# Second value projection in another bank, identity multiplications on a waiting PE, and weights loaded by head groups, in the first stage of an eight-core decoder

## What was changed

There are three parts, all in `layer0_attention`.

1. `v1` of each group no longer goes through `pr0`/`pr1` but through `ot`. The order in which PE issues the work is the same. The bank turns for the others are dealt out again, now six uses for each group.
2. PE multiplies the identity by itself into `tp`, a result that nobody reads: 16 times before it waits for x, 4 times after the latent projection, and 2 and 4 times after the transposes of the latents.
3. The weights are loaded by groups of heads: first group of wq, wk, wqr and wv, the second group of these, wo of the first group, the two last groups of the four, and the rest of wo. The six small loads of tables and norm weights are issued by ScalarE ahead of its first activation, and no longer by SyncE.

```diff
--- before.py
+++ after.py
@@ -149,18 +149,27 @@
 
         PROJ = ("q0", "q1", "k0", "k1", "r", "v0", "v1")
         FIRST_HALF, SECOND_HALF = PROJ[:4], PROJ[4:]
-        fills = [f"c{b}" for b in range(B)] + [f"{p}g{g}" for g in range(NG) for p in PROJ]
+        in_ot = [f"v1g{g}" for g in range(NG)]
+        fills = [f"c{b}" for b in range(B)] + [f"{p}g{g}" for g in range(NG) for p in PROJ[:-1]]
         parts = lambda use: 4 if use[0] in "cr" else 1
         pr = [Bank(ctx, nc, f"pr{i}", [(f, parts(f)) for f in fills[i::2]]) for i in range(2)]
         proj_bank = {f: pr[n % 2] for n, f in enumerate(fills)}
         sc = [Bank(ctx, nc, f"sc{i}", [(f"d{i}", 2)] + [(f"s{u}", 1) for u in range(i, UNITS, 2)]) for i in range(2)]
         tp = Bank(ctx, nc, "tp", [(f"p{u}", 1) for u in range(UNITS)])
-        ot = Bank(ctx, nc, "ot", [(f"o{u}", 1) for u in range(UNITS)])
+        ot_uses = in_ot[:1]
+        for u in range(UNITS + 1):
+            if u % B and u // B + 1 < NG:
+                ot_uses.append(in_ot[u // B + 1])
+            if u >= 1:
+                ot_uses.append(f"o{u - 1}")
+        ot = Bank(ctx, nc, "ot", [(use, 1) for use in ot_uses])
+        proj_bank.update({use: ot for use in in_ot})
         y = [Bank(ctx, nc, f"y{b}", [("x", 1), ("y", 1)]) for b in range(B)]
         banks = [*pr, *sc, tp, ot, *y]
 
         x_in, wd_in, tables_in, norm_in = sem("x_loaded"), sem("wd_loaded"), sem("tables_loaded"), sem("norm_weights_loaded")
-        wq_in, wqr_in, wk_in, wv_in, wo_in = (sem(n + "_loaded") for n in ("wq", "wqr", "wk", "wv", "wo"))
+        first_in = {n: sem(n + "_first_group_loaded") for n in ("wq", "wk", "wqr", "wv", "wo")}
+        second_in, rest_in, wo_rest_in = sem("second_group_loaded"), sem("last_groups_loaded"), sem("wo_other_groups_loaded")
         made = sem("constants_made")
         sq_done = sem("latent_squares_summed")
         rms_ready = Steps(ctx, nc, "rms_steps", "eps rstd")
@@ -176,17 +185,28 @@
             g = u // B + 1
             return [f"{p}g{g}" for p in (SECOND_HALF if u % B else FIRST_HALF)] if g < NG else []
 
+        def weights(groups):
+
+            def columns(width):
+                return slice(groups.start * HG * width, groups.stop * HG * width)
+
+            heads = columns(1)
+            return [(wq[:, :, columns(DN)], dram["wq"][:, :, columns(DN)], "wq"), (wk[:, heads, :], dram["wk"][:, heads, :], "wk"),
+                    (wqr[:, :, columns(DR)], dram["wqr"][:, :, columns(DR)], "wqr"),
+                    (wv[:, columns(128)], dram["wv"][:, columns(128)], "wv")]
+
         @block.sync
         def _(sp):
             sp.dma_start(xin[:], dram["x"].rearrange("b p n -> p b n")).then_inc(x_in, 16)
             sp.dma_start(wd[:], dram["wd"]).then_inc(wd_in, 16)
-            for tile, name in ((cosk, "cosk"), (sink, "sink"), (cosq, "cosq"), (sinq, "sinq")):
-                sp.dma_start(tile[:], dram[name]).then_inc(tables_in, 16)
-            for tile, name in ((qnw, "qnw"), (kvnw, "kvnw")):
-                sp.dma_start(tile[:], dram[name]).then_inc(norm_in, 16)
-            for tile, name, loaded in ((wq, "wq", wq_in), (wk, "wk", wk_in), (wqr, "wqr", wqr_in), (wv, "wv", wv_in),
-                                       (wo, "wo0", wo_in)):
-                sp.dma_start(tile[:], dram[name]).then_inc(loaded, 16)
+            for tile, source, name in weights(slice(0, 1)):
+                sp.dma_start(tile, source).then_inc(first_in[name], 16)
+            for tile, source, name in weights(slice(1, 2)):
+                sp.dma_start(tile, source).then_inc(second_in, 16)
+            sp.dma_start(wo[:, 0:HG, :], dram["wo0"][:, 0:HG, :]).then_inc(first_in["wo"], 16)
+            for tile, source, name in weights(slice(2, NG)):
+                sp.dma_start(tile, source).then_inc(rest_in, 16)
+            sp.dma_start(wo[:, HG:H0, :], dram["wo0"][:, HG:H0, :]).then_inc(wo_rest_in, 16)
 
             for name in ("wkvx", "wqx", "bout"):
                 sp.dma_start(cross[name][:], dram[name]).then_inc(cross_in, 16)
@@ -195,36 +215,45 @@
 
         @block.tensor
         def _(pe):
+            def keep_busy(count):
+
+                for _ in range(count):
+                    pe.matmul(tp.t[:, 0:128], ident[:], ident[:], start=True, stop=True)
+
+            def weights_of(name, g):
+                if g == 0:
+                    pe.wait_ge(first_in[name], 16)
+                elif g == 1 and name == "wo":
+                    pe.wait_ge(wo_rest_in, 16)
+                elif g <= 2:
+                    pe.wait_ge(second_in if g == 1 else rest_in, 4 * 16)
+
             def project(use):
                 kind, g = use[:2], int(use[-1])
                 bank = proj_bank[use]
                 pe.wait_ge(bank.drained, bank.empty(0, use))
                 if kind[0] == "q":
-                    if use == "q0g0":
-                        pe.wait_ge(wq_in, 16)
+                    weights_of("wq", g)
                     for j in range(2):
                         n = (HG * g + 2 * int(kind[1]) + j) * DN
                         for c in range(2):
                             mm = pe.matmul(bank.t[:, j * B * T:(j + 1) * B * T], wq[:, c, n:n + DN],
                                            latT[:, c].rearrange("p b t -> p (b t)"), start=(c == 0), stop=(c == 1))
                 elif kind[0] == "k":
-                    if use == "k0g0":
-                        pe.wait_ge(wk_in, 16)
+                    weights_of("wk", g)
                     for j in range(2):
                         mm = pe.matmul(bank.t[:, j * B * T:(j + 1) * B * T], wk[:, HG * g + 2 * int(kind[1]) + j, :],
                                        kvT[:].rearrange("p b t -> p (b t)"), start=True, stop=True)
                 elif kind[0] == "r":
 
-                    if g == 0:
-                        pe.wait_ge(wqr_in, 16)
+                    weights_of("wqr", g)
                     for j in range(2):
                         n = (HG * g + 2 * j) * DR
                         for c in range(2):
                             mm = pe.matmul(bank.t[:, j * B * T:(j + 1) * B * T], wqr[:, c, n:n + 2 * DR],
                                            latT[:, c].rearrange("p b t -> p (b t)"), start=(c == 0), stop=(c == 1))
                 else:
-                    if use == "v0g0":
-                        pe.wait_ge(wv_in, 16)
+                    weights_of("wv", g)
                     mm = pe.matmul(bank.t[:], kvT[:, int(kind[1]), :], wv[:, g * D:(g + 1) * D], start=True, stop=True)
                 mm.then_inc(bank.filled, 1)
 
@@ -263,8 +292,8 @@
             def output(u):
                 g, b = divmod(u, B)
                 pe.wait_ge(ot.drained, ot.read(0, f"o{u}"))
+                weights_of("wo", g)
                 if g == 0:
-                    pe.wait_ge(wo_in, 16)
                     pe.wait_ge(y[b].drained, y[b].empty(0, "y"))
                 for j in range(HG):
                     h = HG * g + j
@@ -273,6 +302,7 @@
                     mm.then_inc(y[b].filled, 1)
 
             pe.wait_ge(made, 5)
+            keep_busy(16)
             pe.wait_ge(x_in, 16)
             for b in range(B):
                 pe.wait_ge(y[b].drained, y[b].empty(0, "x"))
@@ -286,6 +316,7 @@
                 for c in range(NC):
                     mm = pe.matmul(sc[b].t[:, 0:QR + KVR + DR], xT[:, c, b, :], wd[:, c, :], start=(c == 0), stop=(c == NC - 1))
                 mm.then_inc(sc[b].filled, 1)
+            keep_busy(4)
             for b in range(B):
 
                 bank = proj_bank[f"c{b}"]
@@ -296,6 +327,7 @@
                     pe.transpose(bank.t[0:QC, c * T:(c + 1) * T], lat[:, b, c * QC:(c + 1) * QC], ident[:])
                 pe.transpose(bank.t[:, 2 * T:3 * T], kvc[:, b, :], ident[:])
                 pe.transpose(bank.t[:, 3 * T:4 * T], kr[:, b, :], ident[:]).then_inc(bank.filled, 1)
+                keep_busy(2 + b * 2)
             for b in range(B):
                 pe.wait_ge(proj_bank[f"c{b}"].drained, proj_bank[f"c{b}"].read(0, f"c{b}"))
             for p in PROJ:
@@ -328,6 +360,10 @@
                 else:
                     act.activation(v[:, g % 2, int(kind[1]), :], bank.t[:], ACT.Copy).then_inc(bank.drained, 1)
 
+            for tile, name in ((cosk, "cosk"), (sink, "sink"), (cosq, "cosq"), (sinq, "sinq")):
+                act.dma_start(tile[:], dram[name]).then_inc(tables_in, 16)
+            for tile, name in ((qnw, "qnw"), (kvnw, "kvnw")):
+                act.dma_start(tile[:], dram[name]).then_inc(norm_in, 16)
             for b in range(B):
                 act.wait_ge(y[b].filled, y[b].full(0, "x"))
                 act.activation(xT[:, :, b, :], y[b].t[:].rearrange("p (c t) -> p c t", c=NC), ACT.Copy).then_inc(y[b].drained, 1)
```

## The computation

```python
def _L0_attn_ref(x, wq_down, q_norm_w, wq_up, wq_rope, wkv_down, kv_norm_w, wkv_up, wk_rope, wo):
    QR, KVR = (192, 128)
    DN, DR, DV = (128, 64, 128)
    qc = rms_norm(x @ wq_down, q_norm_w)
    q_nope = (qc @ wq_up).reshape(bs, seq_len, H, DN)
    q_pe = (qc @ wq_rope).reshape(bs, seq_len, H, DR)
    kvc = rms_norm(x @ wkv_down, kv_norm_w)
    kv = (kvc @ wkv_up).reshape(bs, seq_len, H, DN + DV)
    k_nope, v = (kv[..., :DN], kv[..., DN:])
    k_rope = (x @ wk_rope).reshape(bs, seq_len, 1, DR)
    q_pe = apply_rope(q_pe, cos, sin)
    k_rope = apply_rope(k_rope, cos, sin)
    k_rope = jnp.broadcast_to(k_rope, (bs, seq_len, H, DR))
    q = jnp.concatenate([q_nope, q_pe], axis=-1)
    k = jnp.concatenate([k_nope, k_rope], axis=-1)
    scores = jnp.einsum('bqhd,bkhd->bhqk', q, k) * scale
    probs = jax.nn.softmax(scores.astype(jnp.float32) + mask, axis=-1).astype(q.dtype)
    out = jnp.einsum('bhqk,bkhd->bqhd', probs, v).reshape(bs, seq_len, H * DV)
    return out @ wo
...
x = _layernorm(x + _L0_attn_ref(x, ...), axis=-1)
# then: layernorm(x + sublayer) for cross attention, a gated feed-forward,
# a second attention, a weighted-key-value recurrence and a quantized feed-forward
```

## Where the time went without the edit

| | |
|---|---|
| time, median of 3 runs | 499.31 us (499.28 to 500.78) |
| the profiled execution's own time | 496.33 us |
| its span (slowest of 8 cores) | 494.4 us (492.0 to 494.4) |
| mean granted TensorE clock of the cores | 0.864 to 0.878 |
| PE, VectorE, ScalarE, GpSimd busy in the span | 76%, 54%, 35%, 23% |
| 0 to 128 us of the span (about the first stage), PE busy | 106.8 us |
| 60 to 128 us, PE busy | 62.5 us |

### Profiler output for the unedited kernel

How to read it: one execution, slowest core, us unless ns; L and a number is a source line. 1 busy time by engine, 2 the same in 40 slices (tenths; PEclk the granted TensorE clock), 3 DMA queues, 4 the chain that set the end, 5 groups by cost and what they waited for, 6 DMA issues and landing times. The chain is left out here.

```text
span 494.4 us, 6450 instructions; the slowest of 8 cores (492.0 to 494.4 us)
## 1 busy us (share of the span) xinstructions
PE 375.1 (76%) x2320; PEld 226.5 (46%) x2320; DVE 267.4 (54%) x565; ACT 174.7 (35%) x472; POOL 116.0 (23%) x188
## 2 busy tenths in 40 slices
PE   4789798989699999999985899994297981003564
PEld 2458575756245444444442666652196640002231
DVE  0133324242368575577542337766817539997864
ACT  2312222223047566556541465511116602202430
POOL 1101111112124332424421133333510005521001
PEclk9879799999999999999998799989588986555959
DMA  8993000000099900000000983413900000000001
GB/s 204 240 370 134 1 1 0 1 0 1 0 297 300 322 40 2 1 0 1 1 0 5 302 310 98 131 30 90 309 11 2 1 0 0 1 0 0 0 1 42
DMA packets 7718, 40.20 MB, mean 81 GB/s; under 512 B 1844, under 2 KB 2632, under 8 KB 4808
## 3 DMA queue, kind: packets, MB, share of 16 engines
q1 hardware_dynamic: 7688, 39.79, 26.2%
HBM read 39.26 MB, written 0.53 MB: 80 GB/s over the span
## 5 line engine op out<-in xcount | busy, mean ns | idle before, releaser
L781 POOL TENSOR_SCALAR px<-px,xinv 128x512 f32<-128x512 f32 x64 | 43.1, 691 | 75.2 <-DVE xinv L702 75.2
L697 DVE TENSOR_REDUCE xmax<-xs 128x1 f32<-128x512 f32 x64 | 41.0, 683 | 26.9 <-PE xs L589 26.9
L647 ACT ACTIVATE px<-xs,xmax 128x512 f32<-128x512 f32 x64 | 43.6, 687 | 32.1 <-DVE xmax L697 32.1
L597 PEld LDWEIGHTS xt<-identf,px 128*128 128x128 f32 x256 | 28.5, 141 | 21.4 <-issue 19.4
L597 PE MATMUL xt<-identf,px 128*128 128x128 f32 x256 | 34.2, 275 | 3.8 <-ACT pT L641 3.4
L457 POOL TENSOR_SCALAR pa<-pa,ainv 128x128 f32<-128x128 f32 x32 | 11.3, 372 | 90.4 <-DVE ainv L434 90.4
L589 PE MATMUL xs<-kx,qx 64*128 64x512 f32 x128 | 31.8, 615 | 0.7 <-ACT qx L657 0.7
L612 PE MATMUL xo<-pT,vx 128*64 128x512 f32 x128 | 30.8, 604 | 0.9 <-DVE x L727 0.9
L271 PE MATMUL y<-wo,oaT 128*128 128x512 f32 x64 | 29.0, 596 | 0.8 <-DVE oaT L438 0.8
L361 ACT ACTIVATE pa<-pa,amax 128x128 f32<-128x128 f32 x32 | 12.4, 390 | 46.7 <-DVE amax L430 46.7
L1416 PE MATMUL bank<-identf,kT_no 128*128 128x128 f32 x8 | 2.2, 435 | 33.5 <-DVE kT_no L1772 33.5
(11 more groups left out here) (311 smaller groups left out, 816.5 us busy)
## 6 DMA issues: line engine op xcount, KB each, us to landing
d<-dram_d_in SPq DMA_DIRECT2D x2, 4096.0 KB, 29.0
w_rows<-dram_w_in SPq DMA_DIRECT2D x8, 1024.0 KB, 6.6
wo<-dram_wo_in SPq DMA_DIRECT2D x1, 4096.0 KB, 32.2
wk<-dram_wk_in SPq DMA_DIRECT2D x2, 1024.0 KB, 13.1
wv<-dram_wv_in SPq DMA_DIRECT2D x2, 1024.0 KB, 16.7
wq<-dram_wq_in SPq DMA_DIRECT2D x1, 1536.0 KB, 12.6
rows<-dram_rows_in SPq DMA_DIRECT2D x1, 1280.0 KB, 27.8
early_square<-dram_agg_in SPq DMA_DIRECT2D x1, 1024.0 KB, 5.6
```

The lines of the kernel that those rows point to most:

```text
L597: mm = pe.transpose(xt[e].t[:, m * 128:(m + 1) * 128], px[:, t % 4, e, m * 128:(m + 1) * 128], ident[:])
L647: act.activation(px[:, t % 4, e, :], bank.t[:], ACT.Exp, bias=xmax[:, t % 4, e:e + 1], accum_out=xsum[:, t % 4, e:e + 1]).then_inc(bank.dr ...
L697: dve.tensor_reduce(xmax[:, t % 4, e:e + 1], bank.t[:], X, ALU.max, negate=True).then_inc(x_max[e], 1)
L781: pool.tensor_scalar(tile, tile, xinv[:, t % 4, e:e + 1], 1.0, ALU.mult, ALU.mult).then_inc(x_norm[e], 1)
```

## A guess before measuring

It took the first 128 us to be bound by TensorE's in-order stream. Terms of 2.9 + 3.4 + 1.0 + 1.5 + 5 + 4.2 = 18 us, less 1.5 us, gave 482.8 us, 8 times in 10 between 479 and 489.

## Timing with the edit

The kernel now needs 2.9% less time.

The changed kernel takes 484.91 us in the median against 499.29 us before: a ratio of 0.9708 with a 95% interval of 0.967 to 0.9746, 14.4 us faster. The forecast was 482.8 us in a range of 479 to 489. Executions in which some cores of the chip ran some per cent longer at a lower clock are left out wherever spans of several executions are compared, and as only two of the seven times of the kernel before beside the last two experiments were free of this, 496.6 and 499.7 us, these two experiments are set beside the 499.5 us of the other four.

A forecast was written before the change was run, and what follows sets the result against it.

The forecast's parts named there:

- Its terms behind the first scores: Group 0 scores regain 1.5 us, group 1 loses wait and slow stretch, 5; groups 2 and 3 save bare waits, 4.2.
- The early term: Latent projection's 16 records, 8.34 us, would take 5.4 at full-speed cost: 2.9 us go.
- don't delay the transposes: Condition on the latent projection's 2.9 us: the 16 products ahead of x wake the engine without delaying the transposes.
- took off 1.5 us: Deduction of 1.5 us for idle products landing on the path or a clock that drops anyway in one place.
- the way to the other side: Early clock not raised, products delay x's transposes 3 us, wd lands later, new slow stretches: 502 us; chance of slower 0.03.
- Its terms of 18 us: Sum of all predicted gains on TensorE's path: 2.9 + 3.4 + 1.0 + 1.5 + 5 + 4.2 us.
- The query term: Group 0's query projections took 6.99 us, group 1's 3.62; identity products filling the gaps before them save 3.4 us.
- Loads don't bind: First stage: TensorE waits for no weight after 9.3 us; no gain sized.
- smaller first pieces land sooner: Weight loads: smaller first pieces arrive earlier; no size given.
- The later stages simply start earlier: After the first stage: all 18 us lie on TensorE's path, and later stages just start earlier.

The follow-up runs named there:

- the last two experiments: Kernel before with 8 identity products ahead of each v1, old bank kept: 493.2 us; changed kernel without the 16 products ahead of x: 487.12 us.
- the other four: Kernel before with only v1's bank moved, 487.05 us; only identity products, 497.2; only new loads, 500.77; changed kernel without any product, 488.91.

## Looking back

### Why the prediction was right, and where its terms were off

**The main cause is the bank of the second value projection, v1.** With v1 moved to the other bank and nothing else changed, the kernel took 487.05 for 499.51 us, 12.5 us less, and the first stage ended 12.4 us sooner of the changed kernel's 16.2 (means of the cores: 119.9 and 116.1 for 132.3 us). The products of the identity bring 5.3 us of the stage (121.4 us without them, 116.1 with them), and the new loads cost 1.5 (119.9 us with the bank alone, 121.4 with bank and loads). From the first scores to the stage's end the kernel before took 96.7 us, the changed one and the one with the bank alone 85.6 each: all of these 11.1 us are the bank's.

**It works in two ways, and each was measured.** With v1 left in its old bank and its 2.08 us of waiting filled with products of the identity, the wait stayed and the clock did not fall: the stage ended 5.1 us sooner, 4.1 us of it after the first scores. The wait itself with what hung on it is the other 7.0 us: from the start of v0, the first value projection, to that of v1 it was 3.1 us and is 0.9, which makes 6.7 us in three groups. The prediction had said just that, that a wait of 2.08 us costs itself and a stretch at a granted clock of 0.50 after it. Its terms behind the first scores, 1.5, 5 and 4.2 us, make 10.7 where 11.1 was measured.

**Which waits the clock fell behind, the prediction read from one core.** It took the first two groups' waits as followed by a slow stretch, 1.5 and 5 us, and those of the last two as bare, 4.2 us. That is so on core 7, from which it read, and on three others. On cores 1 and 4 it is the other way round, and on cores 2 and 6 three of the four waits are followed by one. The sum held all the same. Between the first scores and the stage's end the clock was low for 6.8 to 8.3 us on six cores and 13.7 us on cores 2 and 6. Filling the waits won 3.4 to 3.5 us there on the six and 6.1 us on the two, and the bank alone 10.3 to 10.5 and some 13 us.

**The early term was the one mis-sized: 2.9 us for the latent projection, of which 0.9 reached the path.** The query projections began at 20.0 us in the mean for 20.9. On the slowest core the projection did speed up as said, 5.43 for 8.34 us; in the mean of the cores it gained 2.3 us, 4.9 from the start of its first record to that of its last, for 7.2. But it also began 1.5 us later, at 10.0 for 8.5. The 16 products at the low clock occupied TensorE until 8.2 us on the slowest core, and x was transposed at 7.6 us in the mean for 5.5; with the products alone the projection began 0.5 us later, at 9.0. With the new loads alone, where wd lands later, it began 1.0 us later, at 9.6. The prediction had made the first of these a proviso ("don't delay the transposes") and took off 1.5 us for all such things in one sum, and it named the second only as the way to the other side. Its terms of 18 us stand against 16.2 in the stage; that the 1.5 us taken off nearly cover the difference is in part luck, as no row sized them. The products are still worth their place: without the first 16 the kernel took 487.1 us for 484.9, and the stage ended 2.2 us later; without any it took 488.9 us.

**The query term was read from a core with one of the longest slow stretches.** 6.99 us became 3.69, the 3.4 us that were forecast on that core; but between the start of the queries and the first scores the products alone brought 2.9 us in the mean of the cores, since the slow stretch had ended sooner on some: core 2 took 13.5 us between these marks and core 7 15.4. With bank and products it is 10.5 us on every core.

**"Loads don't bind" held, "smaller first pieces land sooner" did not help.** TensorE waited for no weight after the latent projection in the first stage, in either kernel. With only the loads changed the kernel took 500.8 us for 499.5, as the latent projection began 1.0 us later. This part of the change is a small loss, which the two others cover.

**"The later stages simply start earlier" held for the mean of the cores and not for the slowest.** With each core's stage ended 16.2 us sooner in the mean, the cores' mean span over all executions fell by 15.9 us, from 494.9 to 479.0, but the metric by 14.4: that is most of the 2 us between 482.8 and 484.9. The slowest core lay 3.7 us above the mean of the eight, for 2.7 before. In the profiled execution the span after the first stage was 360.6 to 361.6 us on all cores before; after, 360.5 to 361.0 on six cores, but 366.8 on core 1 and 366.3 on core 6. Nothing in the program differs between them; the granted clock was 0.50 for 123.9 us of this span on these two and for 103.7 to 110.4 us on the others. Two cores of the changed kernel at the start of the cross attention, first core 0 and then core 6, in their timelines:

```profile
117.36 2.04 PE L605 MATMUL pj<-cin,wkvx 128*128 128x512 f32 x2 [4.09 <-DVEq L728]
119.19 1.55 PE L607 MATMUL xt<-x,wqx 128*128 128x512 f32 x2
120.58 1.02 PE L609 MATMUL xt<-wkvx,cin 128*128 128x512 f32 x2
```

```profile
117.65 2.04 PE L605 MATMUL pj<-cin,wkvx 128*128 128x512 f32 x2 [4.09 <-DVEq L728]
119.48 1.91 PE L607 MATMUL xt<-x,wqx 128*128 128x512 f32 x2
121.19 1.92 PE L609 MATMUL xt<-wkvx,cin 128*128 128x512 f32 x2
```

After the same idle 4.09 us both run slowly, core 0 until the clock rises at 120.2 us and core 6 until it rises at 123.2. The output projection of the second attention shows it again: 8.58 us on core 0, 9.90 on core 6, for the same 16 records. Each such place gives or takes 1 to 2 us by core, and the slowest core pays for the most of them.

Part of this can be a price of the early products, and the cause stays open. In the three kernels that have them ahead of the query projections (the changed one, the one with the products alone, and the changed one without the first 16 of them) the slowest core lay 3.7 to 4.3 us above the mean, and in the five others 2.0 to 2.8 (9 executions with the products alone against 18 of the kernel before on the same chip; 3 to 10 of the rest). The mean lengths of the rest in the profiles, 361.1 to 363.5 us, have another order: the four above 363 us are the four kernels in whose profiles cores, in two of them not all eight, ran at a granted clock of 0.81 for some 6 to 15 us in all behind the first stage, and no such stretch stands in the other four.

The Trainium skill's page "TensorE: Matmul & The Clock Gate", section "What's actually happening", says that the low clock of 1.2 GHz is the array's default and that activity releases it to 2.4 GHz, and that the moment depends on a phase that the kernel does not set. The traces agree: 0.50 and 1.00 are the levels between which the windows of the first stage move, and two cores with the same work left the low one 3 us apart, at 120.2 and 123.2 us. Its section "A second HAM failure mode: psum-queue depth-cycling" says that short idle times between groups of matmuls, from cycling through PSUM banks, can make the clock fall again and again. The waits of 2.08 us for a bank agree with it: 18 of the 32 on the eight cores had a stretch at 0.50 behind them, and with v1 in the other bank, or with the waits filled, none of these stretches was left.

### What to carry to other kernels

When TensorE waits for a PSUM bank, look at the granted clock of the 6 us behind the wait as well as at the wait, and on every core: here 3.5 us of a gain of some 10.4 us lay there on six cores and 6.1 of 13.0 on two, and either another bank or products of no use in the gap brought them back. A bank whose next user comes later in the same engine order is the better cure, as it takes both. Size each term on the mean of the cores. Expect the slowest core to keep part of the gain when later stages have slow stretches of changing length.

### What was not expected of the hardware

- The latent projection ran slowly before (on core 7 its records stand 0.64 us apart up to 15.2 us and 0.32 after), though the windows show a granted clock of 1.00 from 0 to 20 us. The first record of the clock on that core stands at 15.2 us, and a window without one reads as 1.00. In this first stretch only the durations show the clock: 16 records took 8.34 us before and 5.43 after.
- With v1 in the other bank a gap of 1.42 us ahead of the first scores left the clock full on all eight cores. Of the 32 waits of 2.08 us in the kernel before 18 were followed by a granted clock of 0.50 and 14 were not, and for the same wait of the same program it differs by core: v1 of the third group took 1.12 us on core 7 and 2.07 on core 1. The length of one gap does not decide it alone.
- With six small tables on another queue and 1.1 MB of first weight pieces issued sooner, wd landed 7.2 to 9.5 us after its issue by core, 8.3 in the mean, for 6.6 to 8.0 and 7.3 before, at the same total of bytes.
